# Scatters and returns of the expert stages chained by their landings, and every step re-ordered

## The edit

A scatter now waits until the batch's scatter before it has landed in HBM, and a return until the batch's return before it has landed. The first of each has no such wait. The scheduler knows of these waits, as needs of the step, and all its priorities have new values, so the order of the steps on all five engines is another. What each step does is unchanged.

```diff
-LEADS = dict(full=(255, -861, 35, -1248), ffn1=(-2190, -369, 1256, -292), ...
+LEADS = dict(full=(612, -1374, 245, -1738), ffn1=(-2781, 460, 2697, 1388), ...
-URGENT = dict(back=-538, ..., scatter=-1799, scores_causal=127, ..., up=-232, ...
+URGENT = dict(back=-1407, ..., scatter=-1435, scores_causal=1201, ..., up=-38, ...
-SHORT = dict(pe=2713.0, act=1232.0, dve=660.0, pool=8422.0, sp=20888.0)
+SHORT = dict(pe=1688.0, act=1276.0, dve=653.0, pool=3270.0, sp=30271.0)
-SWITCH, WORTH = 95.0, 132262.0
+SWITCH, WORTH = 95.0, 297104.0
...
-            placed = [add("scatter", [("pool", 2230, "")], dict(slots=slots, y=normed, zero=zeroed), b=b, i=i, xn=xn,
-                          dmas=lambda s: [("y_out%s" % b, 2, 1500, 100)])["dma"] for i in range(NT)]
+            placed = []
+            for i in range(NT):
+                placed.append(add("scatter", [("pool", 2230, "")], dict(slots=slots, y=normed, zero=zeroed, landed=placed[-1:]), b=b, i=i, xn=xn,
+                                  dmas=lambda s: [("y_out%s" % b, 2, 1500, 100)])["dma"])
...
-                back = add("back", [("pool", 1115, "")], dict(rows=[down["rows"]], to=[to["dest"]]), b=b, t=t, yt=group["yt"], dmas=...
+                back = add("back", [("pool", 1115, "")], dict(rows=[down["rows"]], to=[to["dest"]], landed=[back["dma"]] if t else []), b=b, t=t, yt=group["yt"], dmas=...
...
# in scatter(s) and in back(s), ahead of the indirect transfers
+                w.wait_all(s.needs["landed"])
```

More of the change, by code:

```diff
@@ L19 @@
 HOP = 200.0
-LEADS = dict(full=(255, -861, 35, -1248), ffn1=(-2190, -369, 1256, -292), causal=(1344, -940, -673, -1278), local=(676, 1039, -1035, -260), ffn2=(1396, -1042, -2327, -1978), padded=(-809, -1105, -1289, -326), moe1=(471, -269, -737, -1313), sink=(-135, -798, -1617, 1910), moe2=(464, -2117, -2332, -1428))
-URGENT = dict(back=-538, biased=-2049, combine=620, consts=3065, dest=-2877, divide_causal=-2667, divide_full=-372, divide_local=613, divide_padded=-444, divide_sink=-1448, down=1422, experts_in=-844, gate_exp=-923, gate_w=-1341, k_padded=-1010, kv_global=1907, latent=495, load_causal=1376, load_full=-3071, load_local=1437, load_padded=-181, load_sink=1842, mbd=-1432, mixed=-260, narrow=429, norm=173, ones=-566, ones_rows=-1999, out=-867, padding=1345, product_causal=-2517, product_full=4428, product_local=-1164, product_padded=-2972, product_sink=-303, project_causal=2196, project_full=-2125, project_local=-1022, project_padded=694, project_sink=1417, q_global=-1052, qk_rstd=-2696, qk_scaled=-3351, qk_squares=975, qkv=573, ranks=-654, residual=4076, route=3056, rows_in=2601, rstd=2257, scaled=-1341, scaled_dirs=-2505, scatter=-1799, scores_causal=127, scores_full=-3199, scores_local=2574, scores_padded=-803, scores_sink=-1994, slot_load=1908, slot_turn=174, split_all=295, split_hi=3700, split_lo=-1519, split_out_causal=552, split_out_full=-1922, split_out_local=2913, split_out_padded=-4843, split_out_sink=3136, squares=-3367, stats=1451, store=-592, top_full=379, top_padded=-282, top_sink=11, tops_full=-1399, tops_in_full=575, tops_in_padded=-1184, tops_in_sink=-1234, tops_out=4166, tops_padded=4758, tops_sink=-427, tops_turn=966, turn=842, turn_add=2252, turn_mul=2066, up=-232, v_full=193, v_padded=-1174, weights=939, widen=1201, with_h=3459, zero=2082)
@@ L22 @@
-SHORT = dict(pe=2713.0, act=1232.0, dve=660.0, pool=8422.0, sp=20888.0)
+LEADS = dict(full=(612, -1374, 245, -1738), ffn1=(-2781, 460, 2697, 1388), causal=(755, -1403, -1082, -1998), local=(-1413, 1615, 334, 792), ffn2=(-116, 3702, 27, -1041), padded=(-709, -620, -578, -537), moe1=(2002, -1619, -128, -1231), sink=(731, 825, -1719, 1095), moe2=(1635, -2335, -4529, -263))
+URGENT = dict(back=-1407, biased=-2021, combine=2156, consts=3807, dest=-4467, divide_causal=-3275, divide_full=-850, divide_local=135, divide_padded=-865, divide_sink=-3482, down=1573, experts_in=-2524, gate_exp=-2098, gate_w=-853, k_padded=-3159, kv_global=239, latent=-1625, load_causal=587, load_full=-6014, load_local=3474, load_padded=765, load_sink=453, mbd=-2446, mixed=408, narrow=1935, norm=583, ones=-1840, ones_rows=-214, out=524, padding=1296, product_causal=-2366, product_full=3263, product_local=1866, product_padded=-3621, product_sink=-1426, project_causal=2938, project_full=-3369, project_local=-3164, project_padded=2235, project_sink=1984, q_global=-1713, qk_rstd=-3331, qk_scaled=-3267, qk_squares=1867, qkv=1515, ranks=-2444, residual=875, route=3717, rows_in=541, rstd=1280, scaled=-2779, scaled_dirs=-2182, scatter=-1435, scores_causal=1201, scores_full=-1691, scores_local=3556, scores_padded=-1211, scores_sink=-2286, slot_load=3928, slot_turn=1171, split_all=2032, split_hi=4693, split_lo=-2727, split_out_causal=657, split_out_full=-3408, split_out_local=2950, split_out_padded=-2541, split_out_sink=6082, squares=-3776, stats=657, store=-423, top_full=5, top_padded=-729, top_sink=125, tops_full=15, tops_in_full=5493, tops_in_padded=-1734, tops_in_sink=-3386, tops_out=5067, tops_padded=3970, tops_sink=-1440, tops_turn=1840, turn=660, turn_add=1031, turn_mul=2086, up=-38, v_full=993, v_padded=-1369, weights=-540, widen=-67, with_h=2845, zero=-839)
@@ L793, in experts @@
                 s.use["hm"].give(down["down_mm"])
-                back = add("back", [("pool", 1115, "")], dict(rows=[down["rows"]], to=[to["dest"]]), b=b, t=t, yt=group["yt"], dmas=lambda s: [("back%s" % s["yt"].i, 1, 1500, 50)])
+                back = add("back", [("pool", 1115, "")], dict(rows=[down["rows"]], to=[to["dest"]], landed=[back["dma"]] if t else []), b=b, t=t, yt=group["yt"], dmas=lambda s: [("back%s" % s["yt"].i, 1, 1500, 50)])
                 group["back"].append(back["dma"])
```

## The program it belongs to

```python
x = x + attn_a0(ln(x));  x = x + ffn0(ln(x))
x = x + attn_b0(ln(x));  x = x + ffn0(ln(x))      # attn_b0: causal, then local
x = x + attn_a1(ln(x));  x = x + moe(ln(x))       # padded window of 32
x = x + attn_b1(ln(x));  x = x + moe(ln(x))       # window of 128 and 4 sinks

def moe(x):                       # per token, DM = 128, DE = 352
    y = rmsnorm(x, rms_w)
    vals, idx = top_k(y @ gate_w.T, 2);  w = softmax(vals)
    out[e] = (silu(y @ W1[e].T) * (y @ W2[e].T)) @ W3[e].T
    return x + sum(w_full[e] * out[e])                          # w_full: w at the two chosen experts
```

## Baseline

| | |
|---|---|
| time, median of 3 | 2485.07 us (2480.21 to 2490.39) |
| the profiled execution | 2485.34 us, span 2483.5 us |
| busy TensorE (PE) | 2168.8 us, 87% |
| busy VectorE (DVE), ScalarE (ACT) | 1656.9 us, 67%; 1441.5 us, 58% |
| busy GpSimd (POOL) | 663.9 us, 27%, 597 instructions |
| scatters, first and last start | 1436.2 and 2384.9 us, 128 transfers |
| returns, first and last start | 1486.9 and 2468.4 us, 184 transfers |
| chain of work that ended last | PE 46%, DVE 22%, DMA 8%, POOL 7%, ACT 6% |
| mean granted TensorE clock | 0.945 of full speed |

### Its profile

How to read it: one execution, slowest core, us unless ns; L and a number is a source line. 1 busy time by engine, 2 the same in 40 slices (tenths; PEclk the granted TensorE clock), 3 DMA queues, 4 the chain that set the end, 5 groups by cost and what they waited for, 6 DMA issues and landing times.

```text
span 2483.5 us, 61918 instructions
## 1 busy us (share of the span) xinstructions
PE 2168.8 (87%) x25852; PEld 1227.7 (49%) x25874; DVE 1656.9 (67%) x3651; ACT 1441.5 (58%) x2121; POOL 663.9 (27%) x597
## 2 busy tenths in 40 slices
PE   5588898789988999999899989798999889978997
PEld 2111231133222433323466448566877588756987
DVE  7888888776788776503745336874767876666655
ACT  1177657668777687899666764355344434434432
POOL 2400000020010212100233343324453444223653
PEclk8699999999999999999999999898999999988998
DMA  5601100111011111211233035225364267413676
GB/s 166 227 16 37 32 15 15 48 41 29 25 47 53 53 30 53 60 21 31 66 72 91 18 121 171 88 51 170 114 196 123 87 205 220 132 59 94 203 243 200
DMA packets 156238, 231.06 MB, mean 93 GB/s; under 512 B 19504, under 2 KB 79408, under 8 KB 155704
## 3 DMA queue, kind: packets, MB, share of 16 engines
q1 hardware_dynamic: 140952, 202.69, 27.7%
q0 software_dynamic: 9984, 20.73, 2.4%
q10 hardware_dynamic: 5024, 3.67, 0.6%
HBM read 152.17 MB, written 75.40 MB: 92 GB/s over the span
## 4 chain that ended last, share of the span: by engine, by line
PE 46%; DVE 22%; DMA 8%; issue 7%; POOL 7%; ACT 6%; SPq 3%; ACTq 0%; DVEq 0%; POOLq 0%
DVE MS L1530 11%; PE PS L1137 10%; PE PS L1186 6%; PE PS L1120 5%; ACT PT L1293 5%; PE PS L1100 4%; POOL scr_y L1753 3%; PE PS L1203 3%; PE PS L999 2%; PE PS L1087 2%; PE PS L970 2%; PE PS L1009 2%; DVE XN L1397 2%; DMA KO<-scr_k_sink 1%; PE PS L1147 1%
## 5 line engine op out<-in xcount | busy, mean ns | idle before, releaser
L1293 ACT ACTIVATE PT<-PS 128x1024 f32<-128x1024 f32 (+5 forms) x1216 | 1026.4, 907 | 417.7 <-PE PS L1120 410.8
L1530 DVE TENSOR_REDUCE MS<-PS 128x2 f32<-128x1024 f32 (+4 forms) x736 | 788.0, 1100 | 251.9 <-PE PS L1100 249.4
L1137 PE MATMUL PS<-PT,VA 128*9 128x512 f32 (+9 forms) x6720 | 575.2, 441 | 8.6 <-ACT PT L1293 7.7
L1120 PE MATMUL PS<-QO,KO 51*64 51x512 bf16 (+11 forms) x6304 | 444.2, 311 | 44.7 <-DVE MS L1530 16.4
L1100 PE MATMUL PS<-KO,QO 48*64 48x512 bf16 (+2 forms) x3520 | 304.0, 342 | 88.2 <-DVE MS L1530 72.2
L1120 PEld LDWEIGHTS PS<-QO,KO 51*64 51x64 bf16 (+2 forms) x6304 | 185.8, 107 | 244.3 <-ACT PT L1293 83.7
L1100 PEld LDWEIGHTS PS<-KO,QO 48*64 48x64 bf16 (+1 forms) x3520 | 131.7, 107 | 345.5 <-DVE MS L1530 194.1
L1186 PE MATMUL PS<-SG,WB 128*128 128x128 f32 x2208 | 281.1, 279 | 9.3 <-DMA WB<-in_mW 8.2
L1186 PEld LDWEIGHTS PS<-SG,WB 128*128 128x128 f32 x2208 | 263.8, 194 | 15.4 <-DMA WB<-in_mW 9.3
L1761 POOL DMA_INDIRECT scr_o<-SG,TO x184 | 178.6, 971 | 250.3 <-ACT SG L1335 230.8
L1137 PEld LDWEIGHTS PS<-PT,VA 128*9 128x9 f32 (+3 forms) x6720 | 126.8, 91 | 176.8 <-issue 118.0
(11 more groups left out here) (166 smaller groups left out, 2391.8 us busy)
## 6 DMA issues: line engine op xcount, KB each, us to landing
WB<-in_mW SPq DMA_DIRECT2D x184, 384.0 KB, 3.9
PT<-scr_y SPq DMA_DIRECT2D x40, 264.0 KB, 4.2
PT<-scr_o SPq DMA_DIRECT2D x16, 512.0 KB, 5.0
KO<-scr_k_full SPq DMA_DIRECT2D x32, 204.0 KB
QO<-scr_q_full SPq DMA_DIRECT2D x32, 192.0 KB
QO<-scr_q_causal SPq DMA_DIRECT2D x32, 192.0 KB
QO<-scr_q_local SPq DMA_DIRECT2D x32, 192.0 KB
QO<-scr_q_padded SPq DMA_DIRECT2D x32, 192.0 KB
```

The costliest lines, as they stand in the source:

```text
L1120: p = mm(pb[c:c + n, h2, at:at + tn], k[:, k0 + c:k0 + c + n], q[:, t0:t0 + tn], start=not masked, stop=True, skip_group_check=masked)
L1137: p = mm(bank[32 * h:32 * h + D + 1, c0:c0 + tn], va[0:kn, :], pt[0:kn, h % 2, at:at + tn], start=s["first"] and j == 0, stop=s["last"] an ...
L1293: e = activation(pt[0:r, :, a:b], ps[0:r, :, a:b], ACT.Exp, scale=s["A"].scale)
L1530: v.tensor_reduce(to, got, AX.X, ALU.max).then_inc(S["top"], 1)
```

## Measured

Run time went up by 4.5%.

The changed kernel takes 2600.21 us (2595.6 to 2611.19, 8 runs) against 2491.12 us (8 runs of the kernel before): a ratio of 1.0454, 95% interval 1.043 to 1.0477. The loss is 109 us, above the range that was forecast.

A forecast was written before the change was run, and what follows sets the result against it. From 1436 us on it took TensorE as the limit, with GpSimd's in-order queue held by landing waits. 2485 us + 12 (scatters) + 10 (last returns) - 7 (new order) = 2500 us, range 2448 to 2555 us.

The forecast's parts named there:

- forecast of +15 us: Whole kernel: 2485 us before the change, 2500 us predicted after it, slower by over 0.5% given 0.48.
- No loss arises in the first 1430 us: Start of the kernel: no chain of landings exists there, only the re-ordering touches it.
- a return chained in about 3.2 us: Last returns: chained within one batch each needs about 3.2 us, where they stood 2.1 us apart.
- the order's own effect: Re-ordering of all steps: taken as -7 us, spread some 30 us, as TensorE's 315 us idle leave room.
- the returns, +10 us: Kernel's end, last batch running alone: nine chained tiles at 1.1 us each; nothing lost where two batches alternate.
- The landing of 3.0 us: Returns: time from a return's issue to its landing, followed by the load of the rows and the end.
- The scatters: Chained scatters: seven runs carry up to 17 us each, 120 us in all, a tenth on the path: +12 us.
- The landing of 3.7 us: Scatters: median from issue to landing; with 1.3 us it gives a chained tile period of about 5.0 us.
- The rival order effect: New order fills the chains' gaps and takes some 35 us of TensorE's attention idle: 2450 us; faster by over 0.5%: 0.34.

## Afterwards

### Why the forecast of +15 us met a loss of 109 us

**The cause of the measured outcome.** Waiting for each landing before the next transfer leaves one transfer in flight for each batch, and GpSimd's queue is in order. A return right behind the one it waits for then starts 3.0 us after it at best and 4.3 us in the median, while TensorE can deliver an expert tile every 2.1 us, the spacing of the last two returns in the kernel before. GpSimd falls behind, and the three buffers that hold the expert rows until they are returned (SG) come free late: ScalarE waited 62.9 us for them, against 7.1 us with the waits left out, and TensorE 24.8 us for ScalarE in turn, against 0.6. TensorE stands idle longer and runs at a lower granted clock. With the waits left out and the order of all steps kept, the kernel took 2470.6 us in place of 2600.2. With two transfers of a batch in flight in place of one it took 2476.7 us, with 80 us of GpSimd's waits for landings left. So the cost is neither the order nor that there are waits at all, but that the chain is one deep.

**Where the forecast was right.** No loss arises in the first 1430 us, and a return chained in about 3.2 us is near the best case of 3.0 us. The sign of the order's own effect was right too, forecast -7 us, measured -17 us (ratio 0.9938); with the spread of 30 us that the forecast gave it, this is little more than luck.

**The step that failed: the returns, +10 us.** The forecast said that nothing is lost where two batches alternate, and charged 1.1 us for nine last returns only. With the chain on the returns alone the kernel lost 103.5 us. The waits occurred at 92 of 184 returns in the changed kernel, 2.7 us each, 33 of them before 1950 us, so they are no matter of the end alone. Three things were wrong. First, the batches mostly don't alternate: 117 of the 176 returns that can wait stand directly behind their own batch's return before, and these carry 230 of the 248.5 us of waits. Between 2497 and 2515 us, for instance, five returns in a row each waited for the one just before, and such a run goes at the pace of the landings. Second, the wait stands at the head of the one queue, so that the other batch's returns, ready or not, stand behind it. Third, the period was too short. The landing of 3.0 us was taken from a single row, at the quiet end of the kernel; in the last 100 us of the changed kernel three in a row on the chain that ended last took 3.6 to 4.4 us, and the longest known one of the run 8.9 us. To the landing the forecast added 0.2 us, where 0.75 us pass before the next return starts. With the weight loads cut to an eighth the median period fell from 4.3 to 3.2 us and the kernel took 81 us less.

**The scatters were mis-sized: +12 us forecast, +36 us measured** with the chain on them alone. The forecast took 120 us of latency in seven runs of eight tiles and put a tenth of it on the path. Both terms were off. A run with nothing between its tiles did take some 16 us longer (17.8 to 33.3 us), as forecast, but that was the only such clean one: with other work already between the tiles, all eight runs together grew by 57 us, from 212 to 269. Of these 57 us, 36 us reached the end, most of them and not a tenth. The expert stage of a batch begins with the scatter, and its slots are loaded only when all 16 transfers have landed; the buffer XN, which the scatters read, also comes free only then, and VectorE waited 19.9 us for it, and not at all in the same order without the waits. The landing of 3.7 us that the forecast used is known of 32 of the 128 scatters only; chained tiles followed each other every 3.8 us at best, where 5.0 was forecast.

**The clock was left out.** TensorE's idle time grew by 81 us between the two kernels of one order, and its busy time by 45 us for the same matmuls, as the mean granted clock fell from 0.956 to 0.930. In the last 152 us it was 0.81, against 0.93 without the waits. A forecast that counts only the gaps misses a third of this loss. Of the 81 us, 24 are TensorE's wait for the late SG buffers and 18 its wait for normalised tiles; the rest is spread over waits for VectorE in attention and smaller ones, and how each of these hangs on the late landings was not traced.

**The rival order effect.** The strongest way to the other side was that the new order fills the gaps of the chains. It does half of this: the same waits on the old order cost 250 us (2737.8 us), on the new one 130 us. In the old order still more returns, 149 of 176, stand directly behind their own batch's. Without re-ordering the change would have been a loss of 10%.

The Trainium skill, DMA: Bandwidth & Descriptors, section "Anatomy of one DMA — SWDGE (gpsimd) path", gives a transfer issued by GpSimd a fixed cost of about 2.0 us, most of it the wait for the receipt of the write, worst for HBM. The shortest landings agree: no known return of 64 KB landed in less than 2.2 us from issue. But the page calls this cost nearly constant, and landings ran up to 8.9 us here. The section "Latency and other measured facts" of the same page says that a lighter load of HBM makes this fixed cost smaller, from 2 us of access latency at high load to 0.2 us on average. The run with small weight loads agrees in direction (median period of chained returns 4.3 to 3.2 us), though it can't tell HBM from the DMA engines.

### What to carry to other kernels

Before a chain of landings is added, compare its period (landing under load and the wait's release: 3.0 us at best and 4.3 us in the median here) with the pace at which the bottleneck engine delivers what is to be moved (2.1 us here). If the chain is slower, keep one more transfer in flight with semaphores of their own; here that took back nearly the whole loss, 2600.2 to 2476.7 us. An engine that is busy only 25% of the span can still be the limit: look at what its queue waits for, and charge a wait in a queue in order to everything behind it.

### What the runs showed of the hardware

- Indirect transfers of one batch and another can be issued every 1.26 us (0.96 us and a gap of 0.30 us), but returns chained by their landing only every 3.0 us at best: at least 2.2 us to land, and 0.75 us (median) from the landing to the start of the next.
- Landings depend on the other traffic. With the weight loads cut from 384 to 48 KB the scatters of the one batch whose landings are known in most runs landed in a median 2.3 us, against 2.8 us in the changed kernel (32 transfers each), and chained returns followed each other every 3.2 us in place of 4.3. That fewer scatters in flight make each one land sooner is not shown: for this batch the median was 3.7 us in the kernel before, and 3.6 us with the chain on the scatters alone.
- Late supply cost TensorE twice here: 81 us of new idle time came with 45 us of longer busy time for the same matmuls at a lower granted clock. With the waits added to the order of the kernel before it was idle 507 us and busy 2223.9 us, at a clock of 0.911.
